# Order of work in the attention-only steps: weighing behind the next scores, earlier q and k of block 1, later split of x for block 2

**Profile.** The page is one execution under the profiler, slowest core; times in us unless marked ns, Lnnn a source line. Parts: engine busy times, 40 slices in busy tenths (PEclk is TensorE's granted clock), DMA queues, the critical chain, the costliest instruction groups (busy, mean ns, idle before and its releaser), DMA issues.

```text
span 1265.1 us, 21736 instructions
## 1 busy us (share of the span) xinstructions
PE 1240.1 (98%) x7246; PEld 999.1 (79%) x7246; DVE 812.4 (64%) x1508; ACT 646.6 (51%) x1858; POOL 515.0 (41%) x540
## 2 busy tenths in 40 slices
PE   9989999999999999999999999999999999999997
PEld 6566777778778778778777778888888888888886
DVE  6989767746856855865865852329667457557544
ACT  4767655644644644644644641456465274274332
POOL 4566423632642542542453661429554025014201
PEclk9999999999999999999999999999999999999999
DMA  6784897886886787687689967897885765674521
GB/s 164 213 236 118 258 334 266 226 286 205 225 278 206 226 269 222 205 257 252 196 230 322 346 237 269 292 340 279 319 327 188 242 214 179 210 258 166 175 92 50
DMA packets 110382, 296.49 MB, mean 234 GB/s; under 512 B 13376, under 2 KB 22208, under 8 KB 110144
## 3 DMA queue, kind: packets, MB, share of 16 engines
q1 hardware_dynamic: 110032, 294.46, 72.5%
q10 hardware_dynamic: 240, 0.66, 0.2%
HBM read 205.93 MB, written 80.22 MB: 226 GB/s over the span
## 4 chain that ended last, share of the span: by engine, by line
PE 90%; DMA 3%; DVE 2%; POOL 2%; SPq 1%; issue 1%; ACT 0%; ACTq 0%; DVEq 0%; POOLq 0%
PE bank L892 39%; PE bank L1047 24%; PE bank L981 7%; PE bank L814 5%; PE bank L802 4%; PE bank L827 4%; PE bank L719 3%; PE bank L739 2%; PE bank L728 1%; DMA ring_raw<-in_wffn 1%; PE bank L899 1%; DMA xT_raw<-in_xT 1%; DMA ring_lo<-w_lo_d 0%; PE bank L782 0%; PE bank L1022 0%
## 5 line engine op out<-in xcount | busy, mean ns | idle before, releaser
L1047 PE MATMUL bank<-op_hi,wc 128*128 128x512 f32 x880 | 281.3, 390 | 0.0
L1722 POOL TENSOR_TENSOR prob<-prob,inv 128x512 f32<-128x512 f32 x128 | 133.2, 1042 | 219.6 <-DVE inv L1376 219.6
L892 PE MATMUL bank<-h_hi,ring_hi 128*128 128x512 f32 x512 | 206.2, 403 | 2.3 <-DVE ring_lo L1445 2.0
L892 PE MATMUL bank<-h_hi,ring_lo 128*128 128x512 f32 x512 | 200.2, 391 | 0.0
L892 PE MATMUL bank<-h_lo,ring_hi 128*128 128x512 f32 x512 | 199.5, 390 | 0.0
L1098 ACT ACTIVATE prob<-merged_s,low 128x128 f32<-128x128 f32 x512 | 198.5, 398 | 0.0
L1047 PEld LDWEIGHTS bank<-op_hi,wc 128*128 128x128 f32 x880 | 165.4, 188 | 33.4
L1047 PE MATMUL bank<-op_lo,wc 128*128 128x512 f32 x440 | 171.9, 391 | 0.0
L1088 ACT ACTIVATE merged_s<-bank 128x256 f32<-128x256 f32 x192 | 63.2, 381 | 197.1 <-PE bank L802 197.1
L1454 DVE TENSOR_TENSOR op_lo<-r,op_hi 128x512 fp32r<-128x512 f32 x112 | 96.8, 868 | 48.7 <-ACT op_hi L1179 48.5
L1352 DVE COPY_PREDICATED merged_s<-take_s,bank 128x256 f32<-128x256 uint8 x192 | 73.9, 440 | 75.9 <-ACT merged_s L1088 75.5
(11 more groups left out here) (143 smaller groups left out, 2565.7 us busy)
## 6 DMA issues: line engine op xcount, KB each, us to landing
ring_hi<-w_hi_d SPq DMA_DIRECT2D x84, 512.0 KB, 5.7
ring_lo<-w_lo_d SPq DMA_DIRECT2D x84, 512.0 KB, 7.1
wc<-wc_d SPq DMA_DIRECT2D x84, 512.0 KB, 3.5
qk_s<-qk_d SPq DMA_DIRECT2D x120, 192.0 KB, 7.1
h_d<-h_s SPq DMA_DIRECT2D x64, 256.0 KB, 5.6
r<-h_d SPq DMA_DIRECT2D x64, 256.0 KB, 6.2
qk_d<-qk_hi SPq DMA_DIRECT2D x28, 512.0 KB, 6.1
wc_d<-wc SPq DMA_DIRECT2D x28, 512.0 KB, 5.0
```

The source lines that it names most:

```text
L892: mm = pe.matmul(acc[:, :], w, a, start=(first and n == 0), stop=(last and n == 2))
L1047: mm = pe.matmul(ps_tile[m][:, :], wt, a, start=(o in OPENS and kk == 0 and n == 0), stop=(kk == QK - 1 and n == 2), skip_group_check=True)
L1722: pool.tensor_tensor(p[:], p[:], inv[T % 2][:].unsqueeze(2).broadcast_to([P, GH, P]), ALU.mult).then_inc(prob_ready, 1)
```

**Starting point.**

| | us |
|---|---|
| median of 3 | 1268.52 |
| lowest, highest | 1267.14, 1268.58 |
| profiled execution | 1267.81 |
| its span | 1265.1 |
| PE busy in the span | 1240.1 (98%) |
| PE weight loads busy | 999.1 (79%) |
| DVE busy | 812.4 (64%) |
| ACT busy | 646.6 (51%) |
| POOL busy | 515.0 (41%) |

**Reference program.**

```python
def attn(x):                                   # 16 heads of 16, window of 128 tokens, causal
    q, k, v = split(x @ Wqkv)                  # Wqkv 256 x 768
    q, k = rope(q), rope(k)
    s = einsum("bhqd,bhkd->bhqk", q, k) / sqrt(16)
    w = softmax(where(allowed, s, -inf))
    return (w @ v) @ Wout
def ffn(x):                                    # hidden 1024
    h = silu(x @ w1.T * s1) * (x @ w2.T * s2)
    h = gelu(h @ h1.T * sh1); h = gelu(h @ h2.T * sh2)
    return h @ w3.T * s3
x = layernorm(x + attn(x))
x = layernorm(x + ffn(x))
```

**Change tried.** Weighing moves in steps 5 to 23: the one of T-5 is done right behind the scores of T; step 23 does two. The projections A and B of block 1, first half, with their rotation, stores and loads, come one step earlier; the second half stays. V of pair 0 goes behind the transposes, as V of pair 1 did. The split of x of block 2 moves from step 17 to step 18, on DVE right behind the merge; its load stays in step 16. The warm products are dealt out anew: 3 in step 6, 5 in step 8, and 5 more in step 19. On ACT the high part of a feed-forward weight chunk is made ahead of that step's other copies.

```diff
-LOAD_2, SPLIT_2 = 16, 17
+LOAD_2, SPLIT_2 = 16, 18
...
-TIGHT = (5, 7)
+TIGHT = (6,)
...
-RAMP_LAST = (("V", 1), ("P", 0), ("P", 1), ("N", 0), ("N", 1))
+RAMP_LAST = (("V", 0), ("V", 1), ("P", 0), ("P", 1), ("N", 0), ("N", 1))
...
+def qk_block(T, step, hf):
+
+
+    if hf == 0 and att_block(T + 1, step) == 1:
+        return 1
+    b = att_block(T, step)
+    return b if (b, hf) != (1, 0) else None
...
@@ attention_step(T), PE @@
                 scores(T)
+                if T > LAG_WEIGH:
+                    weigh_behind(T - LAG_WEIGH - 1)
                 uses = misc_uses(T, True) + misc_uses(T, False)
...
-                if not uses or T == FFN_AT - 1:
+                if not uses or T in (SPLIT_2 + 1, FFN_AT - 1):
                     warm(ps_ffn[2], wq_hi[:, 0, 0:P], wq_hi[:, 1, 0:TB],
                          WARM_TIGHT if T in TIGHT else WARM_STEP)
                 if T >= LAG_TURN:
                     prob_transpose(T - LAG_TURN)
-                if T >= LAG_WEIGH:
+                if T == FFN_AT - 1:
                     weigh_behind(T - LAG_WEIGH)
                 for use in last:
                     misc(*use)
@@ ACT @@
                     exponentials(T - 1)
+                for j in range(SLOTS):
+                    if T == RAW_STEP[j] + 1:
+                        weight_top(j)
                 for m in HIGH_STEP.get(f, ()):
...
-                for j in range(SLOTS):
-                    if T == RAW_STEP[j] + 1:
-                        weight_top(j)
@@ DVE @@
                     merge(T)
+                if T == SPLIT_2:
+                    x_top(2)
                 if T < FFN_AT - 1:
                     rotations(T)
...
                 a = split_block(T)
-                if a is not None:
+                if a is not None and a > 2:
                     x_top(a)
```

More of the change, by code:

```diff
@@ L185, in misc_uses @@
         for n, step in enumerate(steps):
-            b = (proj_block if kind == "P" else att_block)(T, step)
+            b = qk_block(T, step, n) if kind in "AB" else (proj_block if kind == "P" else att_block)(T, step)
             if b is not None and (b > 0 or step >= 0) and ((kind, n) in EARLY and (kind, b) != ("P", NB - 1)) == early:
@@ L617, in _ @@
                 for hf in range(2):
-                    b = att_block(T, QK_B[hf] + 3)
+                    b = qk_block(T, QK_B[hf] + 3, hf)
                     if b is not None and b > 0:
@@ L636, in _ @@
                 for hg in range(NG):
-                    b = att_block(T, QK_LOAD[hg])
+                    b = qk_block(T, QK_LOAD[hg], hg // 2)
                     if b is not None and (b > 0 or hg == 3):
@@ L1278, in _ @@
                 for hf in range(2):
-                    a = att_block(T, QK_B[hf] + 2)
+                    a = qk_block(T, QK_B[hf] + 2, hf)
                     if a is not None and a > 0:
                         qk_top(a, hf)
-                for j in range(SLOTS):
-                    if T == RAW_STEP[j] + 1:
-                        weight_top(j)
                 if T == WO_STEP:
@@ L1329, in rotations @@
                 for hf in range(2):
-                    a = att_block(T, QK_A[hf] + 1)
+                    a = qk_block(T, QK_A[hf] + 1, hf)
                     if a is not None and a > 0:
@@ L1333, in rotations @@
                         rope_first(a, hf, ps_misc)
-                    a = att_block(T, QK_B[hf] + 1)
+                    a = qk_block(T, QK_B[hf] + 1, hf)
                     if a is not None and a > 0:
```

**Predicted.** VectorE was taken to set the pace from step 7 to step 17; -0.5 us there and +1.2 us at block 2's split of x gave about +0.7 us, so 1269.2 us, range 1265.3 to 1272.3.

**Outcome.** The edit cost 0.93% of the run time.

The changed kernel takes 1279.68 us (median of 4, 1278.94 to 1280.41), the one before 1267.87 us beside it: the ratio is 1.0093, with a 95% interval of 1.0076 to 1.0111. It is slower by 11.8 us, outside the predicted range of 1265.3 to 1272.3. The profiled execution took 1279.29 us and has a span of 1277.5 us, 12.4 more than before.

The account below looks back on a forecast made before the run.

Parts of the forecast that it names:

- the late weighing: Around step 19: the last head group's copy waits for the weighing on ScalarE, ahead of v's copy; about 0.5 us more.
- the earlier weight copies: High parts of feed-forward weights made earlier on ScalarE: said to move little, with no size given.
- VectorE sets the pace: Steps 7 to 17: VectorE busy 19.03 and 18.57 of 20 us, so PE's slack mostly can't become time.
- The steps ahead of step 19: Steps 7 to 17 with step 3's V and two more warm products: together -0.5 us, between -2.5 and +0.5.
- V of pair 0 behind the transposes costs a little in step 3: Step 3: V no longer fills a wait for normalising; a loss without its own size, inside the -0.5 us.
- this place costs 1.2: Split of x for block 2, step 18: POOL's weights first, V some 2.7 us later, about 2 back; +1.2 us.
- Rotating a half of q and k earlier takes work out of the fullest step: Block 1's first half: one 1.3 us pair of rotation products moves to a step with slack; inside the -0.5 us.

**Why the prediction was wrong.**

The main cause: ready work was put behind a wait on an engine that runs its list in order, and in both places the copy of the heads, which VectorE needs next, came late by it. The weighing now stands on PE a step later, behind whatever PE waits for on the way: in the changed kernel 2.65 us for x in step 19 and 1.40 us for the transfer of q and k ahead of step 16. ScalarE's weight copies now stand ahead of the head copy and wait for a transfer of weights. With the weighing put back alone the kernel took 1275.7 us, with the weight copies put back alone 1275.0, with both 1272.0, against 1279.7 changed and 1267.9 before. So the two account for 7.6 of the 11.8 us. The weighing alone, made on the kernel before, costs 3.7 us (1271.2 against 1267.6).

The prediction failed in two steps: it priced the late weighing at 0.5 us in one place and at nothing elsewhere, and it put the earlier weight copies at nothing without a reason.

The traces show the order at work: a head copy whose weighing had ended stood behind a weight copy that waited 3.54 us for its transfer, and VectorE stood 4.29 us behind it. The Trainium skill has the rule in "PSUM — Partial Sum Buffer", Engine vs sequencer instructions: "ScalarE/VectorE/GpSimdE queues are strict FIFO", and matmuls too start in program order. The traces agree.

Point by point:

1. "VectorE sets the pace, so the weighing behind the scores gives PE slack that it can't turn into time." The first half was right (VectorE was busy 19.03 of 20 us). The second missed that VectorE itself depends on the weighing. Its low part of the heads stands in steps 7, 11, 15 and 19, the weighing it needs came a step later on PE, and the busiest engine got waits of 0.83, 0.97, 1.00 and 6.34 us, where it had only one of 1.10. The steps ahead of step 19 were put at -0.5 us and cost +5.96, but not all by the weighing: 3.2 of it were there at step 5 (point 2), and the earlier q and k have a share (point 4). From step 5 to the first feed-forward product the weighing cost 3.7 us made alone on the kernel before (75.3 against 71.6), and putting it back in the changed kernel gave 3.25.

2. "V of pair 0 behind the transposes costs a little in step 3." In the profiled execution it cost more: PE waited 1.24 us for the normalising, after which the granted clock was 0.62 from 28 to 37 us, V's products took 0.41 us for 0.28, and step 5 came 3.2 us later after step 0. Most of this was not fixed by the order. Five other kernels with the same order had a wait of 1.21 to 1.24 us there; in two of them the granted clock stayed at 1.00, and step 5 came 0.5 us late. With V of pair 0 alone put back the kernel took 1279.5 us, no less than changed. But that edit also put V back ahead of the warm products and transposes in step 19, where the later place was a gain: of the 3.2 us, 2.7 were left when step 19 began, and none at step 20. So the move as a whole cost nothing that was measured, as a loss in step 3 and a gain in step 19 that the prediction had seen in kind.

3. "POOL makes weights ahead of x's low part in step 18, so V of block 2 starts 2.7 us later; this place costs 1.2." The mechanism was right: POOL's 2.55 us of weights stood ahead, V came 3.8 us later after the scores of its step, and with x put first on POOL V came 1.9 us sooner. The kernel then took 1277.5 us, 2.2 less, which its spread (1275.3 to 1282.2) doesn't set apart from no change. The term was mis-sized: step 19 up to the first feed-forward product cost 3.4 us for the 1.2. The price of the head copy behind the late weighing, put at 0.5, was a stand of 7.37 us on ScalarE and 6.34 on VectorE (3.69 and 1.10 before), during which none of the other work of their lists went on.

4. "Rotating a half of q and k earlier takes work out of the fullest step." It did the opposite of helping: POOL's two rotation products (1.27 and 1.28 us) fell ahead of its 2.42 us of weight chunk 0 in the list of step 8, and the normalising came behind both. Before its transposes in steps 9 and 10 PE waited 1.38 us for VectorE, which had its two rotation products first, and 1.55 us for that normalising. With q and k put back alone the waits there were 0.22 and 0.83 us, both for VectorE, and the kernel took 1276.9 us, 2.7 less.

5. "The high parts of weights made earlier on ScalarE move little." This was the largest miss: with these copies alone put back the kernel took 4.7 us less. In the stage behind the first feed-forward product, VectorE's waits for the head copy rose to 10.8 us from 1.6, and the stage took 3.2 us more. As an estimate, 1.4 of that is PE's wait for weights (3.4 us for 2.0 before) and 1.8 the lower clock behind it (0.91 for 1.00 from 160 to 180 us). The traces place 3.1 of the 4.7 us in this stage; the rest isn't placed.

6. The clock stood in no term. From 20 to 40, 80 to 100 and 160 to 180 us the granted clock was 0.83, 0.91 and 0.91, where it was 1.00, 0.91 and 1.00. A mean of 0.83 is 3.4 us of full-clock time missing from 20, and 0.91 is 1.8; so about 5.2 us of full-clock time (3.4 + 1.8) were missing that were not before. How much of it reaches the whole time is not shown. It was 0.50 from 167 to 168 us, right behind a gap of 2.00 us. The Trainium skill ("TensorE: Matmul & The Clock Gate", What's actually happening) says of this clock that "the default state is throttled, and activity releases the throttle", with 1.2 and 2.4 GHz as its levels. The trace agrees in that the low level came behind a gap; that a gap need not bring it is shown by point 2.

What stays open: the undoings don't add exactly. The weight copies give back 4.7 us with the weighing moved, and 3.7 with it in place (1275.7 to 1272.0). With both put back 3.3 us are left by the ratio and 4.5 by the medians (1272.0 against 1267.6). They are shared between the earlier q and k, the late split, V of pair 0 and the warm products in shares that no run separates. The profiles are of one execution each, and the start of step 5 alone differs by 2.9 us between kernels that are alike up to there.

**What to carry to other kernels.**

Before moving an operation on an engine that runs in order, ask which waits it will stand behind or ahead of, and which engine needs it next: a copy that waits for a transfer, put ahead of one that is ready, is paid by every engine behind it. Work that fills a wait and needs nothing from what is waited for belongs ahead of the wait, however small it is. A part of a change that looks like a detail deserves its own sum. And before a part that was undone without effect is called harmless, look at every step in which the edit acts: here a gain of 2.7 us and a loss of the same size hid each other.

**What the runs showed of the hardware.**

The granted clock fell behind short gaps, but not behind each: 1.24 us of idle PE in step 3 of the changed kernel was followed by 0.62 from 28 to 37 us, and 2.00 us that ended at 166.41 us by 0.50 from 167 to 168 us. In the kernel with the weight copies put back, and in the one with the weighing put back, 1.21 us of idle PE at the same place left it at 1.00. Between kernels that are alike up to step 5 its start differs by 2.9 us (13.98 to 16.87 us behind step 0), so one profile can't price such a gap.

Eight transfers of q and k, the first issued at 32.7 us in both, released the scores of step 8 at 43.07 us in the kernel before and at 44.67 us in the one with the weighing alone moved; the slowest of the eight took 8.6 and 10.2 us from issue to landing. The second kernel's ten runs lie between 1267.60 and 1274.67 us, and seventeen of the kernel before between 1265.81 and 1271.34. That ready work behind such a transfer is what widens the spread is likely, but not shown.
